# The scan's output stores issued from ScalarE's queue instead of SyncE's

## What was changed

The store of two chunks' outputs is issued by ScalarE instead of SyncE. Its tensors, its size (32 KB), its semaphores (a rotation of four) and its dependencies stay the same. ScalarE waits until its own second copy has completed, as SyncE did, and issues the store from its own queue before it goes on.

```diff
                     if osl == 1 or ci == NCA - 1:
                         tloc = (wc - osl) * C
-                        P.dma("SP", "ostore",
+                        P.dma("ACT", "ostore",
                               d_o[h8 * 128:(h8 + 1) * 128,
                                   tloc:tloc + (osl + 1) * C],
                               ostg[:, 0:(osl + 1) * 64],
                               [f"ostg{k}" for k in range(osl + 1)],
                               ["d_o"], k=4)
```

## The computation

```python
q = l2norm(x @ Wq); k = l2norm(x @ Wk); v = x @ Wv
alpha = sigmoid(x @ Wg)                       # 8 heads, 128 x 128 state each
def step(S, qkva):
    S = a_t[..., None] * S + k_t[..., None] * v_t[:, :, None, :]
    o_t = einsum('bhkv,bhk->bhv', S, q_t)
    return S, o_t
x = layernorm(x + scan(step) @ Wo)
# scale of a weight: mean(|w|) over the whole matrix, then ternary
wq = clip(round(w / mean(|w|)), -1, 1) * mean(|w|)
x = layernorm(x + bitlinear(gelu(bitlinear(x, w1, b1)), w2, b2))
```

## The kernel as it stood

| | before |
|---|---|
| median of 2 runs | 3517.11 us (3513.25 to 3520.97) |
| profiled execution | 3506.86 us |
| its span, slowest core | 3505.3 us (eight cores: 3487.9 to 3505.3) |
| busy PE / DVE / ACT / POOL | 37% / 43% / 22% / 6% |
| granted clock of TensorE, mean by core | 0.628 to 0.634 |
| stores of `ostg` in the trace | 128, from 431.5 to 1410.4 us |
| issue on SyncE, one store | 319 ns |

### Profiler output for the unedited kernel

One profiled execution on the slowest core, in us unless ns is written; L12 is line 12 of the kernel. 1 busy time (PEld: TensorE's weight loads), 2 busy tenths in 40 slices (PEclk: granted clock), 3 DMA queues, 4 the chain that ended last, 5 costly groups with the idle time before them and its releaser, 6 DMA issues.

```text
span 3505.3 us, 24732 instructions; the slowest of 8 cores (3487.9 to 3505.3 us)
## 1 busy us (share of the span) xinstructions
PE 1291.0 (37%) x5750; PEld 592.7 (17%) x5750; DVE 1491.0 (43%) x3096; ACT 773.3 (22%) x1688; POOL 209.6 (6%) x280
## 2 busy tenths in 40 slices
PE   4555444445345342111111112333334444444442
PEld 2222121122122121000000000111112222221211
DVE  0244333334333333254544454555554444444444
ACT  1100342342343342000000001222222222222221
POOL 0000110110110110011111110000000000000000
PEclk9866655555555555555555555666666676766766
DMA  5211102202211211422222321000000000000000
GB/s 79 39 34 39 34 18 58 70 17 58 70 21 55 70 32 40 132 79 82 80 84 78 84 75 45 12 12 13 12 12 12 12 13 12 13 12 12 12 9 12
DMA packets 120864, 145.12 MB, mean 41 GB/s; under 512 B 73232, under 2 KB 89744, under 8 KB 119568
## 3 DMA queue, kind: packets, MB, share of 16 engines
q0 software_dynamic: 37184, 65.81, 8.1%
q1 hardware_dynamic: 83536, 77.73, 7.6%
HBM read 129.61 MB, written 29.36 MB: 45 GB/s over the span
## 4 chain that ended last, share of the span: by engine, by line
DVE 31%; PE 30%; DMA 14%; ACT 11%; issue 11%; DVEq 1%; POOL 1%; ACTq 0%; SPq 0%; POOLq 0%
PE ps L823 7%; PE ps L920 6%; DMA lneg<-w1t 3%; DMA lneg<-w2t 3%; PE ps L388 3%; PE ps L392 3%; PE ps L275 2%; DVE wsl L898 2%; DVE u1b L894 2%; DVE remz L886 2%; ACT remz L849 2%; DVE wsl L890 2%; DMA wsl<-wg 2%; PE ps L259 2%; DVE sct L845 2%
## 5 line engine op out<-in xcount | busy, mean ns | idle before, releaser
L904 PE MATMUL pt<-c_iden,wsl 128*128 128x128 bf16 x512 | 62.2, 308 | 809.3 <-DVE wsl L898 799.9
L823 PE MATMUL ps<-bigb,wsl 128*128 128x512 bf16 x1024 | 246.6, 406 | 28.5 <-DMA wsl<-n1scr 28.5
L571 DVE SCALAR_TENSOR_TENSOR ssb<-ps,ssb 128x128 f32<-128x128 f32 x288 | 83.8, 291 | 403.6 <-ACT ostg L552 361.8
L700 PE MATMUL ps<-wsl 128*128 128x512 bf16 x256 | 87.8, 519 | 391.5 <-DVE remz L713 367.8
L920 PE MATMUL ps<-biga,wsl 128*128 128x512 bf16 x1024 | 225.3, 381 | 1.3 <-ACT wsl L909 1.3
L539 PE MATMUL ps<-amsk,biga 64*128 64x64 bf16 x256 | 52.7, 206 | 440.9 <-ACT sbf L534 287.6
L830 DVE SCALAR_TENSOR_TENSOR lneg<-ps,scp,cuml 128x512 f32<-128x512 f32 x128 | 96.1, 750 | 252.5 <-PE ps L823 128.4
L904 PEld LDWEIGHTS pt<-c_iden,wsl 128*128 128x128 bf16 x512 | 50.8, 140 | 824.3 <-issue 824.3
L909 ACT ACTIVATE wsl<-pt 128x1024 bf16<-128x1024 bf16 x64 | 65.5, 1024 | 487.1 <-PE pt L904 479.8
L673 DVE TENSOR_SCALAR wsl<-lneg,scp 128x512 bf16<-128x512 f32 x128 | 62.1, 485 | 241.1 <-DMA lneg<-w1t 120.1
L508 ACT ACTIVATE khts<-pt,sct 64x128 bf16<-64x128 bf16 x288 | 103.8, 360 | 210.7 <-PE pt L503 142.3
(11 more groups left out here) (161 smaller groups left out, 2816.1 us busy)
## 6 DMA issues: line engine op xcount, KB each, us to landing
lneg<-w1t POOLq DMA_DIRECT2D x64, 256.0 KB, 2.9
lneg<-w2t POOLq DMA_DIRECT2D x64, 256.0 KB, 2.9
qscr<-biga SPq DMA_DIRECT2D x32, 256.0 KB, 2.3
lneg<-w1t SPq DMA_DIRECT2D x4, 2048.0 KB, 10.8
cuml<-w1t SPq DMA_DIRECT2D x4, 2048.0 KB, 16.1
lneg<-w2t SPq DMA_DIRECT2D x4, 2048.0 KB, 9.5
cuml<-w2t SPq DMA_DIRECT2D x4, 2048.0 KB, 14.5
u1b<-xtm SPq DMA_DIRECT2D x16, 512.0 KB, 4.0
```

The source lines that it names most:

```text
L571: q.scalar_tensor_tensor(ssb[:, nxt * 128:nxt * 128 + 128], psO[:, 64:192], 1.0, ssb[:, cur * 128:cur * 128 + 128], ALU.bypass, ALU.add),
L700: mms.append(lambda q, h8=h8, half=half, otile=otile: q.matmul(ps[half][:, 0:512], otile[:, h8 * 128:(h8 + 1) * 128], WO[:, h8 * 1024 + ha ...
L823: mms = [(lambda q, c=c, s=s, bank=bank, n1a=n1a: q.matmul(ps[bank][:, 0:512], n1a[:, c * 128:(c + 1) * 128], t1q[:, c * 4096 + s * 512:c ...
L904: trs = [(lambda q, cb=bb * 8 + kk, kk=kk, pv=pv: q.transpose(pv[:, kk * 128:(kk + 1) * 128], N2TM[:, cb * 128:(cb + 1) * 128], c_iden[:]) ...
```

## Timing with the edit

The edit hardly moved the run time (-0.25%).

| | before | after |
|---|---|---|
| median | 3514.41 us (3500.49 to 3539.22, 42 runs) | 3504.3 us (3486.53 to 3526.41, 43 runs) |
| ratio after / before | | 0.9975, 95% interval 0.9965 to 0.9986 |
| span of the slowest core in the profile | 3505.3 us | 3509.1 us |
| granted clock of TensorE, mean by core | 0.628 to 0.634 | 0.633 to 0.636 |

The gain is a quarter of a per cent, 8.8 us by the ratio (0.0025 x 3514.41). The two profiled spans differ by less than the runs of one kernel do, and don't decide it.

A forecast was written before the change was run, and what follows sets the result against it. The prediction took the scan's chains of short steps and VectorE's waits for weight loads behind SyncE's stores as what the change acts on: 75 - 15 - 20 = 40 us gained, giving 3477 us, range 3435 to 3512 us.

The forecast's parts named there:

- SyncE's order held the weight loads back: At each head's end in the scan, three stores delay the weight load; without them it issues some 16 us earlier.
- some 75 us would come back: VectorE's waits for weight chunks at head ends: some 9 us per head regained of about 11, up to 75 us.
- ScalarE's issues would cost some 15 us: In the scan, ScalarE's 128 waits and issues, about 0.32 us each, cost 41 us at most, counted as 15 us.
- two or three such stores in each head cost about 20 us in all: Stores beside weight loads land in 5 to 10 us and stop ScalarE through the single staging tile; about 20 us lost.
- The slower outcome, 3560 us: All 128 issues exposed (41 us), stores under loads taking ten microseconds each, early load giving nothing back; no separate chance given.

## Looking back

### Why the prediction was right in direction and wrong in size

The measured change is 8.8 us (ratio 0.9975, interval 0.9965 to 0.9986), and 40 us were forecast. The main cause of the small outcome: moving the store's issue to ScalarE let the first of the two 2 MB weight loads at each head's end follow the load of Q after 0.8 us instead of 16.6 us, which took away 71.7 to 90.8 us of VectorE's waiting, but the output stores issued while these loads are in flight took up to 16.1 us to land instead of 3.2 us at most, and since the outputs go through one staging tile, ScalarE waited 64.2 to 97.3 us for them. With four staging places and no order between the stores, the same change took 58.6 us off the kernel before, so these waits cost some 50 us (the difference of the ratios 0.9975 and 0.9833).

- **That SyncE's order held the weight loads back was right.** Before the change the load stood 16.6 us behind the load of Q, with three stores between them; after it, 0.8 us. With the loads held to their old place and the stores left on ScalarE, VectorE's wait returned and the kernel took 1.0039 of the time before the change. What was not seen is that the load of Q was held too, by 4.9 us, and now also goes out earlier; what that brings alone no run shows.
- **That some 75 us would come back was right, and a little low.** The waits for the two weight tiles had a median of 78.6 us over the cores, and all of it went: both loads have landed when the last chunk is done.
- **That ScalarE's issues would cost some 15 us was right.** With the weight loads held back the kernel was 13.7 us slower than before (5 to 23), 0.11 us for each of 128 stores, where an issue takes 0.33 us and ScalarE stands for 0.51 us before the next instruction. Most of it falls into time in which ScalarE waits for VectorE anyway: its wait before the state copy was 103 to 104 us by core before the change and is 63 to 66 us after it.
- **The step that failed is the size of the stores' wait: "two or three such stores in each head cost about 20 us in all".** The count was somewhat lower than assumed (12 to 15 waits over eight heads, against 16 to 24), and the landing was about right (5 to 10 us were assumed; the chain shows 9.47, 5.41 and 3.20 us in one head). What was wrong is what such a landing costs. It was taken as about 1 us a store (20 us over some 20 stores); with chunks of 2.5 us and the copy due 2.5 us behind the issue, a landing of 7.5 us stops ScalarE for about 5 us, and 14 of them make 70. Measured: 69.3 us of waiting, median of the cores, and some 50 us of the kernel's time. The distance between the copies was in the profile before and the landing was the prediction's own; the product was not worked out.
- **What would have gone wrong even with more staging was not seen.** All stores write one name, so each waits for the one ahead to land. In SyncE's queue, with landings of 1.5 us and a store every 5 us or more, nothing waited for it. In ScalarE's queue it is a wait of the engine that works on the chain: with two or four staging places 24.3 to 50.2 us of it were left, and only with a name for each store did it vanish.
- **The slower outcome, 3560 us, with all issues exposed and the early loads giving nothing back,** was too dark in both terms: 13.7 us of the 41 us were exposed, and the late stores took some 50 of the 78.6 us, not all.

The balance: 78.6 us gone from VectorE, 64 us more on ScalarE (69.3 less 5.3 before), 13.7 us for the issues leave 1 us of gain; 8.8 us were measured. The 8 us between the two can be read as an estimate: a wait for a store takes the place of the 0.94 us that ScalarE else waits for TensorE before that copy, and with 14 such places instead of 4.5 that is 9 us. For the kernel with four places and names the same sum gives 78.6 + 5.3 - 13.7 = 70 us, and 58.6 us (47 to 70) were measured. What takes the last 10 us wasn't isolated; at the scan's end the medians of the cores are 65.6 us apart (1423.0 and 1357.4), and inside the scan TensorE's wait for the gate weights, which had gone, is back with a median of 6.9 us.

Why a small store is slow beside a large load is not separated by these runs. In the kernel before, a store issued at 1037.74, while the 1 MB load of Q was still under way (1032.95, 6.3 us to landing), landed in under 1.8 us; the slow ones were issued beside the weight loads. The Trainium skill, "DMA: Bandwidth & Descriptors", section "Queues, rings and completion order", says that queues share the same DMA engines, each of which serves its queues in turn, a packet at a time. The trace agrees as far as it goes: the store was in a queue of its own and still took 9.47 us in place of 1.5 us. That the engines take turns, and how many turns a store needs, no run here shows.

### What to carry to other kernels

Moving a DMA to another engine's queue changes what the old queue can issue earlier, more than it changes the DMA itself; look at what stood behind it, and then at what the earlier transfer will share the DMA engines with. A transfer with a single buffer is safe only as long as it lands within the time to the buffer's next use: multiply the excess of the landing under load by the number of times it will happen, before counting the gain. And a dependence by the name of a whole DRAM tensor makes stores wait for one another; no wait for it showed while SyncE issued stores that landed in 1.5 us, and 24.3 to 50.2 us of it did in the queue of an engine that computes.

### What the runs showed of the hardware that was not expected

- A 32 KB store that takes 1.5 us alone took up to 16.1 us while 2 MB loads were in flight on another queue. With the weight loads held back, a head's last store, issued beside them, still took up to 10.9 us.
- The issue of a 2 MB load on SyncE took 1.1 to 3.6 us over the eight cores when it came right behind the load of Q (2.25 to 3.15 us on the slowest core), and 0.35 to 0.43 us at its old place (the load of `lneg`).
- The wait of TensorE for the gate weights (`wsl<-wg`), 64.1 to 76.8 us by core before the change, fell to 1.4 us or less after it, and also to 1.3 us or less with the weight loads held, where the time rose. There, as the load of Q goes out earlier, the gate weights are asked for ahead of the weight load (1046.82 and 1050.84), and not behind it as before the change (1051.47 and 1049.55). The wait had lain beside VectorE's waits and reductions; what its going is worth alone no run shows.
